# A memset and a wait for its signal ahead of each indirect transfer of GpSimd, in an attention and mixture-of-experts kernel

### What does this kernel compute?

```python
# 16 x 1024 tokens, D = 256
q = softmax(x @ Wq, axis=-1); k = softmax(x @ Wk, axis=-2); v = x @ Wv
ctx = einsum('bnd,bne->bde', k, v) * scale
x1 = layernorm(x + einsum('bnd,bde->bne', q, ctx) / 256 @ Wo + bo)

logits = x1 @ wr.T                       # 8 experts, top 2 of them
gating = softmax of the two kept logits
dispatch[e, slot] = token                # slots in token order, capacity 5120, T = empty slot
h = gelu(x1[dispatch] @ w1[e] + b1[e])   # 256 -> 1024
y = (h @ w2[e] + b2[e]) * gate
out = layernorm(x1 + segment_sum(y, dispatch))
```

### Which lines change?

Ahead of each indirect transfer of the table entries, the mini rows and results, the block rows, the sums and the results, GpSimd writes zeros to a buffer that nothing reads, and waits for the signal of that write. In the first phase the write is 128x32, in the second 128x128. The first gather of block rows and the first put of zeros stay as they were. The new count arguments only number the waits.

```diff
+        PAUSE_A, PAUSE_B = 32, 128
+        idle_rows = keep("idle_rows", [P, PAUSE_B])
...
+            paused, mini_paused = sem("paused"), sem("mini_paused")
...
+                def breathe(which, count):
+
+                    nc.gpsimd.memset(idle_rows[:, 0:PAUSE_A], 0.0).then_inc(which, 1)
+                    wait_apart(pool, which, count)
...
                 def mini_put(n):
                     wait_apart(pool, mini_y_done, n + 1)
                     for t in range(BT):
+                        breathe(mini_paused, (MINI + n) * BT + t + 1)
                         pool.indirect_dma_start(
...
                 def scatter(b, u, tiles):
                     for t in tiles:
                         for c in range(2):
+                            breathe(paused, b * 2 * TILES + 2 * t + c + 1)
                             pool.indirect_dma_start(
...
                         for c in range(MINI * BT):
+                            breathe(mini_paused, c + 1)
                             pool.indirect_dma_start(
...
+            paused_b = sem("paused_b")
...
-                def gather(n):
+                def breathe(n, k):
+
+                    G.memset(idle_rows[:, 0:PAUSE_B], 0.0).then_inc(paused_b, 1)
+                    wait_apart(pool, paused_b, n * 3 * BT + k + 1)
+
+                def gather(n, k):
                     pool.wait_ge(next_done, n)
                     wait_apart(pool, pick_ready, n)
                     for t in range(BT):
+                        breathe(n - 1, k + t)
                         pool.indirect_dma_start(
...
-                def take_up_sums(n):
+                def take_up_sums(n, k):
 
                     pool.wait_ge(base_done, n + 1)
                     wait_apart(pool, base_ready, n + 1)
                     for t in range(BT):
+                        breathe(n, k + t)
                         pool.indirect_dma_start(
...
-                def put(n):
+                def put(n, k):
                     wait_apart(pool, y_done, n + 1)
                     for t in range(BT):
+                        breathe(n, k + t)
                         pool.indirect_dma_start(
...
                 def body(n, e, eu):
-                    gather(n + 1)
+                    gather(n + 1, 0)
                     root(n)
-                    take_up_sums(n)
-                    put(n)
+                    take_up_sums(n, BT)
+                    put(n, 2 * BT)
```

More of the change, by code:

```diff
@@ L1410, in first_body @@
                 def first_body(n, e, eu):
-                    gather(n + 1)
+                    gather(n + 1, 0)
                     root(n)
-                    put(n)
+                    put(n, BT)
                     pool.wait_ge(put_done, 16 * BT * (n + 1) + 16)
-                    take_up_sums(n)
+                    take_up_sums(n, 2 * BT)
                 def body(n, e, eu):
-                    gather(n + 1)
+                    gather(n + 1, 0)
                     root(n)
-                    take_up_sums(n)
-                    put(n)
+                    take_up_sums(n, BT)
+                    put(n, 2 * BT)
                 experts(pool, body, first_body=first_body)
@@ L1426, in _ @@
                 root(total)
-                put(total)
+                put(total, 0)
                 pool.wait_ge(put_done, 16 * BT * (total + 1) + 16)
```

### Where does the old version spend its time?

How to read it: one execution, slowest core, us unless ns; L and a number is a source line. 1 busy time by engine, 2 the same in 40 slices (tenths; PEclk the granted TensorE clock), 3 DMA queues, 4 the chain that set the end, 5 groups by cost and what they waited for, 6 DMA issues and landing times.

```text
span 2264.3 us, 51124 instructions
## 1 busy us (share of the span) xinstructions
PE 2092.6 (92%) x16208; PEld 2003.8 (88%) x16209; DVE 1450.3 (64%) x4360; ACT 1244.6 (55%) x2769; POOL 1248.8 (55%) x1321
## 2 busy tenths in 40 slices
PE   6999999997769999999999999999999999999996
PEld 6888888886769999999999899999998899999896
DVE  3777777775647675667667555666665576665554
ACT  3556566655535555555555555556455455555553
POOL 1366666666745555555555455455455555555553
PEclk9999999998889999999999999999999999999998
DMA  5243343332131112112112111121121111121111
GB/s 176 86 136 125 107 143 123 116 116 85 50 127 61 58 41 84 42 45 86 47 51 87 48 44 52 49 92 56 51 91 55 56 55 64 63 65 60 60 63 42
DMA packets 102241, 173.30 MB, mean 77 GB/s; under 512 B 26179, under 2 KB 70430, under 8 KB 102064
## 3 DMA queue, kind: packets, MB, share of 16 engines
q0 software_dynamic: 45104, 84.59, 11.9%
q1 hardware_dynamic: 57088, 88.18, 11.6%
HBM read 120.52 MB, written 68.97 MB: 84 GB/s over the span
## 4 chain that ended last, share of the span: by engine, by line
PE 33%; issue 16%; POOL 9%; DVE 4%; another core or an unknown queue 3%; ACT 2%; DMA 2%; POOLq 1%; DVEq 1%; ACTq 0%
PE h_ps L1637 16%; PE y_ps L1653 16%; POOL rows L1369 4%; POOL out L1390 2%; POOL base L1382 2%; ACT h_ps L1458 1%; DMA rows<-x_rows,pick_idx 1%; PE tb_ps L1618 1%; DVE h_lo L1570 1%; POOL rstd_b L1375 1%; POOLq L68 1%; DMA out<-y,put_idx 1%; DVE y L1537 0%; DVE y_raw L1504 0%
## 5 line engine op out<-in xcount | busy, mean ns | idle before, releaser
L1458 ACT ACTIVATE h_ps<-h_ps,b_sb 128x256 f32<-128x256 f32 x1000 | 403.7, 445 | 549.9 <-PE h_ps L1637 522.0
L1653 PE MATMUL y_ps<-w_hi,h_hi 128*128 128x256 f32 x2000 | 575.7, 288 | 27.1 <-DVE h_lo L1570 25.6
L1637 PE MATMUL h_ps<-bt_hi,w_hi 128*128 128x256 f32 x2000 | 564.2, 282 | 13.8 <-issue 11.8
L1637 PE MATMUL h_ps<-bt_hi,w_lo 128*128 128x256 f32 x2000 | 561.9, 281 | 12.3 <-issue 11.8
L1637 PE MATMUL h_ps<-bt_lo,w_hi 128*128 128x256 f32 x2000 | 562.3, 281 | 7.2 <-issue 6.6
L1653 PE MATMUL y_ps<-w_lo,h_hi 128*128 128x256 f32 x2000 | 561.3, 281 | 1.6 <-issue 1.6
L1653 PE MATMUL y_ps<-w_hi,h_lo 128*128 128x256 f32 x2000 | 560.7, 280 | 0.6 <-issue 0.3
L1653 PEld LDWEIGHTS y_ps<-w_hi,h_hi 128*128 128x128 f32 x2000 | 378.4, 189 | 42.9 <-DVE h_lo L1570 39.0
L1637 PEld LDWEIGHTS h_ps<-bt_hi,w_hi 128*128 128x128 f32 x2000 | 377.0, 188 | 20.9 <-issue 15.9
L1637 PEld LDWEIGHTS h_ps<-bt_lo,w_hi 128*128 128x128 f32 x2000 | 377.0, 188 | 14.0 <-issue 13.4
L1637 PEld LDWEIGHTS h_ps<-bt_hi,w_lo 128*128 128x128 f32 x2000 | 377.0, 189 | 12.4 <-issue 12.0
(11 more groups left out here) (276 smaller groups left out, 3654.3 us busy)
## 6 DMA issues: line engine op xcount, KB each, us to landing
xt_raw<-in_x_t SPq DMA_DIRECT2D x32, 512.0 KB
x_raw<-in_x SPq DMA_DIRECT2D x64, 256.0 KB
w_raw<-in_w SPq DMA_DIRECT2D x16, 1024.0 KB
x_rows<-x_sb SPq DMA_DIRECT2D x32, 512.0 KB
out<-alone SPq DMA_DIRECT2D x32, 512.0 KB
slot_table<-entry,where POOLq DMA_INDIRECT x256
out<-y,put_idx POOLq DMA_INDIRECT x253
rows<-x_rows,pick_idx POOLq DMA_INDIRECT x250
```

Of the source, the lines that this page charges most:

```text
L1458: nc.scalar.activation(half, half, ACT.Gelu_apprx_tanh, bias=b1_sb[:, bass.ds(e * FT + 2 * g + i, 1)]).then_inc(gelu_done, 1)
L1637: ins = nc.tensor.matmul(h_ps[:, g, (f % 2) * BLK:(f % 2 + 1) * BLK], w[:, c:c + P], v[:, k, :], start=(i == 0), stop=(i == 3 * DK - 1))
L1653: ins = nc.tensor.matmul(y_ps[:, t, :], v[:, g, h:h + P], w[:, c:c + D], start=(f == 0 and t == 0 and part == 0), stop=(f == FT - 1 and t ...
```

### How fast was the old version?

| | |
|---|---|
| time, median of 3 (lowest, highest) | 2286.63 us (2285.98, 2295.07) |
| profiled execution, its own time | 2266.29 us |
| its span | 2264.3 us, granted clock 0.98 |
| TensorE busy | 2092.6 us, 92% |
| VectorE busy | 1450.3 us, 64% |
| ScalarE busy | 1244.6 us, 55% |
| GpSimd busy | 1248.8 us, 55%, 1321 instructions |
| indirect transfers: entries, rows, sums, results | 256, 250, 250, 252; 1.01 to 1.09 us of GpSimd each |

### What happened to the run time?

Slower: a run takes 10.7% more time than it did.

| | before | after |
|---|---|---|
| time, median of 10 runs each | 2275.31 us | 2519.62 us |
| lowest, highest | 2261.16, 2295.07 | 2515.43, 2521.63 |
| span of the profiled execution | 2264.3 us | 2518.8 us |
| first turn of gathered rows on TensorE | 664.5 us | 747.1 us |
| from there to the end | 1599.8 us | 1771.7 us |

The kernel became slower by a ratio of 1.1067, 95% interval 1.1027 to 1.1108. The two spans differ by 254.5 us: 82.6 us in the first phase, 171.9 us in the second.

A forecast was written before the change was run, and what follows sets the result against it. The prediction took TensorE's matmuls to bound the kernel and summed 2286.6 + 4 + 2 + 2 = 2295 us, including 4 us for the first phase's end and 2 us for its earlier batches. The range was 2284 to 2320 us.

The forecast's parts named there:

- Where GpSimd stands before the change: Whole kernel: TensorE's matmuls bound it, busy 92%; GpSimd, busy 55%, matters only where something waits for it.
- The price of a pause: Each memset with its wait ahead of a transfer: 0.2 + 0.37 + 0.1 - 0.3, about 0.4 us of GpSimd.
- Room in the block: Expert block: two gather pauses (0.8 us) fit in 2.75 us idle, four behind the root (1.6 us) in 1.61 us.
- the right danger: Expert blocks: a pause of 0.75 us would fill all idle time and cost far more; no chance of its own.
- The blocks, 0 to 5 us: Second phase: 0 to 5 us from 125 expert blocks, from the few blocks with less room.
- The first phase, 4 + 2 us: First phase: 4 us at its end, between second and third mini root; 2 us for batches before, norm chain behind scatters.
- The count of the pauses: Whole kernel: about 1,020 added memsets, 256 before table entries, 16 around small blocks, 752 before rows, sums and results.
- The way to the other side: Spaced-out transfers disturb VectorE less in its 25.6 us of waits, issue gaps shrink: about 2272 us; over 0.5% faster 0.08.

### Why was the prediction wrong?

The main cause, outright: a pause (a memset and the wait for its signal) ahead of an indirect transfer costs GpSimd 0.7 to 0.8 us and not 0.4 us, because the transfer begins 0.85 to 0.93 us after a signal that GpSimd had to stand still for. Six pauses make GpSimd's own work 13.5 us per expert block, longer than the block was (mostly 11.8 or 13.1 us). In the first phase (attention and routing) 16 of them, with GpSimd's norm factors, nearly fill a batch. GpSimd, 55% busy before, became the engine that sets both phases: +172 us from 125 blocks and +83 us from the first phase in the two profiled executions (spans of 2264 and 2519 us; the medians are 2275 and 2520 us). With the same memsets and waits, each wait for a signal that had already come, the kernel took 2281 us.

**Where GpSimd stands before the change: right.** That TensorE bounds the kernel (92% busy) and GpSimd only matters through those who wait for it was so: with three pauses in an expert block and none in the first phase, the kernel took 2192 us beside 2200 us for the kernel before.

**The price of a pause, about 0.4 us: this step failed.** The forecast took 0.2 us for the memset and 0.47 us for the gap behind it (0.37 us as behind the root, the one power operation that GpSimd does per block, and 0.1 us for the signal, for which it had no row), less the 0.30 us between two transfers. The memset was right (0.22 us). The gap was 0.85 to 0.93 us. The price is 0.22 + 0.89 - 0.30 = 0.81 us in the second phase and 0.15 + 0.85 - 0.30 = 0.70 us in the first. The 0.37 us came from a place where GpSimd did *not* wait for its own operation. The reading that fits is that there part of the transfer's preparation went on while the root still ran, and that a wait for a signal yet to come ends that overlap; no run shows the preparation itself. What is shown: with every wait moved one signal back the gap was 0.17 us. Most of the 0.85 us isn't the signal's own way: the chain of small operations that makes the norm factors on GpSimd waits for its own signals between them, and there the gap is 0.08 us behind a plain wait and 0.20 us where the wait is followed by an increment of a semaphore, as in the pauses. No run had a plain wait ahead of a transfer. The Trainium skill, "Perfetto Trace Analysis", section "Per-instruction lifecycle: what the profiler-reported window actually captures", says that waiting for and spreading a semaphore fall outside the span that a profile reports; the trace agrees, since none of the 0.85 us is in a busy time and the busy share rose only from 55% to 57%.

The price could be read in the trace of before, at the one place where GpSimd waits for its own operation ahead of an indirect transfer (timeline of GpSimd, before, start of the second phase):

```profile
665.06 0.14 POOL L1396 IOTA put_idx<- 128x2 int32 x1
666.09 1.04 POOL L1399 DMA_INDIRECT out<-y,put_idx  x1 [0.90 <-POOL put_idx L1396]
```

That is the gap of the pause itself, 0.90 us, in one row. Nearly the same number stands in the gathers that wait for VectorE's indices (51 in before, 0.86 us in the median). The copy of the indices below (timeline of VectorE, before) ends at 1502.36 us, and the gather that waits for it starts at 1503.21, 0.85 us later:

```profile
1502.20 0.16 DVE L1491 COPY pick_idx<-table 128x2 int32 x1
```

**Room in the block, 2.75 us of idle time before the root and 1.61 us before the gather against 2.4 us of pauses: wrong twice.** With 0.81 us a pause there are 4.9 us to hide, more than 2.75 + 1.61 = 4.36 us. And of the 1.61 us before the gather, 0.85 us were this same delay behind a signal, which a pause doesn't fill but repeats. The forecast named the right danger, a pause of 0.75 us that fills all idle time, and gave it no time and no chance of its own, so the range ended at 2320 us. With the second phase's memset cut by 80 ns, 0.48 us of GpSimd per block, the kernel took 2469 us, 50 us less: no room was left.

**The blocks, 0 to 5 us: mis-sized, measured 172 us.** Three pauses in a block cost nothing, six lift GpSimd's sum over the block's length, and from there each saved part of it comes off the time. The mean distance of the roots of two blocks rose from 12.57 to 13.92 us.

**The first phase, 4 + 2 us: mis-sized, measured 83 us.** The 4 us for its end were near: from the second to the third root of the small blocks it took 19.27 us in place of 15.60, 3.7 us more, though partly by luck, since eight of the ten transfers between them got a pause and not ten, and a pause cost 0.70 us and not 0.4. The 2 us for the batches before failed. There 16 scatters with their pauses take 31.4 us and the norm chain 5.4 us, which nearly fills the batch (34.6 us on average before, 39.5 us after); the chain stands behind the scatters and came late, so VectorE waited 137.2 us for it where it had waited 4.0. That made 73 us over 15 batches. With the pauses of the first phase left out, the kernel took 2436 us, 84 us less.

**The count of the pauses, about 1,020: right.** There are 1,022, 14 around the small blocks and not 16, which changes nothing.

**The way to the other side, transfers spaced out for VectorE's good, 2272 us: not seen in this change.** TensorE's wait for VectorE, which splits the float32 values into two parts, rose from 25.6 to 51.1 us. The kernel with three pauses in a block and none in the first phase was 0.5% quicker than the one before (0.9921 to 0.9979), with 4 blocks of 13.0 to 13.2 us; nothing ran that shows why.

The lower granted clock (0.945 against 0.98) is no cause of its own: with the shorter memset the clock was the same 0.95, and the time followed GpSimd's sum. In the first phase it was 0.90 against 0.96, in a stretch that GpSimd sets.

Not all is accounted for: with the waits moved one signal back the kernel still took 2281 us where the kernel before took 2200 us beside it. GpSimd had idle time again, so these 80 us aren't the standing still, and their cause is open.

### What carries over to other kernels?

Price a wait by a row in which the same engine waits for a signal that is still to come, ahead of the same kind of operation; a gap behind an operation that isn't waited for can be far shorter. Then add up all that the engine does in one turn of the loop, the gaps included, and hold the sum against the turn's length: the busy share (55% here) leaves the gaps out, and an idle time before a waiting instruction includes its delay after the signal.

### What did the runs show of the hardware?

- An indirect transfer of GpSimd starts mostly 0.81 to 0.95 us after a signal that it had to wait for, its own or VectorE's, 0.30 us after the transfer before it when it waits for nothing, and 0.17 us after a memset when the awaited signal has long come.
- Between arithmetic operations of GpSimd the wait for its own signal leaves 0.20 us when an increment of a semaphore follows the wait, and 0.08 us when none does.
- The kernel before, with the same code, took 2195 to 2216 us at one time and 2248 to 2272 us at another on the same chip. Its blocks are mostly 11.4 to 11.9 us or 13.1 us long, and the slower of two traces has more of the long ones (38 against 26 of 125). Where GpSimd sets the block, the spread is gone: 2515 to 2522 us. Why a block is long is open.
